# A graph layer on one core: VectorE's drains in the dense pass replaced by semaphores of its own instructions, and the index copies of a sort block moved behind the third transfer of the block before

### What does this kernel compute?

```python
def reference(x, src, dst, ...):
    x = x + gnn(_layernorm(x), src, dst, ...)
    x = x + ffn(_layernorm(x)[None], ...)[0]
    return x

def gnn(h, row, col, ...):            # attention over the edges of each node, 8 heads
    s = jnp.einsum('ehd,ehd->eh', q[row], k[col])
    m = jax.ops.segment_max(s, row, num_segments=n)
    p = jnp.exp(s - m[row])
    attn = p / jax.ops.segment_sum(p, row, num_segments=n)[row]
    out = jax.ops.segment_sum(attn[:, :, None] * v[col], row, num_segments=n)
    return out.reshape(n, HIDDEN) @ Wo + bo
# ffn: the half of the rows with the largest router weight goes through gelu(x w1 + b1) w2 + b2
```

### Which lines change?

On VectorE, the drains of a dense slot go away. In their place the last instruction of a step raises a semaphore (`d_sa`, `d_sb`, `d_inv`, `d_sum2`, `d_rec`), and the step that reads its result waits for it. The steps are put in another order: the means of group j+2 (`d_means`) come ahead of the gain of group j-1 (`d_gain`), the shift (`d_shift`) becomes a step of its own between two additions, and the copy of the gate values (`d_gate`) moves from the start of a slot to behind the second statistics. On GpSimd, the two copies of a block's indices and values into their small buffers (`block_of`) move from the block's start to between the third and the fourth transfer of the block before, into the other buffer; the wait for that buffer's earlier transfers moves with them. One block past the list's end is copied and not sent, so VectorE clears `pos_i` once.

```diff
@@ -591,13 +597,12 @@
             pool.drain().then_inc(consts, 1)
-            def scatter_block(k, u, start, n, count, nth):
-                pool.wait_ge(scat[k][u], count + 16)
+            def block_of(k, u, start, n):
                 pool.tensor_copy(idx_blk[0:n, u, :], pos_i[0:n, ds(start, 4)]).then_inc(copied[k], 1)
                 pool.tensor_copy(pay_blk[0:n, u, :], pay[0:n, ds(start, 4)]).then_inc(copied[k], 1)
-                pool.wait_ge(copied[k], nth * 2 + 2)
-                pool.sem_inc(aside, 1)
-                for c in range(4):
+
+            def scatter_block(k, u, n, columns):
+                for c in columns:
                     pool.indirect_dma_start(lists[k % 2], IDX(ap=idx_blk[0:n, u, c:c + 1], axis=0),
                                             pay_blk[0:n, u, c:c + 1], None,
                                             bounds_check=list_end, oob_is_err=False)\
...
@@ -605,17 +610,27 @@
             def sort_pass(k, n, trips):
                 pool.wait_ge(pos_ready, k + 1)
+                pool.wait_ge(scat[k][0], 16)
+                block_of(k, 0, 0, n)
                 with pool.Fori(0, trips) as i:
                     for u in range(2):
-                        scatter_block(k, u, i * 8 + u * 4, n, i * 64, i * 2 + u)
+                        pool.wait_ge(copied[k], i * 4 + u * 2 + 2)
+                        pool.sem_inc(aside, 1)
+                        scatter_block(k, u, n, range(0, 3))
+
+                        pool.wait_ge(scat[k][1 - u], (i + u) * 64 + 16)
+                        block_of(k, 1 - u, i * 8 + u * 4 + 4, n)
+                        scatter_block(k, u, n, range(3, 4))
                 for u in range(2):
                     pool.wait_ge(scat[k][u], trips * 64 + 16)
                     pool.sem_inc(aside, 1)
+                pool.wait_ge(copied[k], trips * 4 + 2)
+                pool.sem_inc(aside, 1)
                 pool.dma_start(pay[:, :], lists[k % 2].rearrange("(p c) k -> p (c k)", p=P)).then_inc(list_in, 16)
             pool.wait_ge(prefilled, 32)
             pool.wait_ge(ctl_ready, 2)
-            first = pool.value_load(ctl[0:1, 0:1], min_val=1, max_val=LC // 8)
+            first = pool.value_load(ctl[0:1, 0:1], min_val=1, max_val=LC // 8 - 1)
             groups = pool.value_load(ctl[0:1, 2:3], min_val=1, max_val=LC // 8 - 2)
             sort_pass(0, EP, first)
             for k in range(1, 4):
...
@@ -1323,6 +1338,7 @@
             dve.memset(join_r[:, :, :], 0.0)
             dve.memset(ends[:, :, :], 0.0)
             dve.memset(cum[:, :], 0.0)
+            dve.memset(pos_i[:, :], 0)
             dve.wait_ge(edges_in, 32)
...
@@ -1587,14 +1603,22 @@
             def d_stats(j, jj, q, n=G):
                 dve.wait_ge(d_in[q], jj * 16 + 16)
                 for k in range(n):
-                    dve.bn_stats(st_a[:, k, :], xg[:, q, k, 0:D])
+                    last_ = dve.bn_stats(st_a[:, k, :], xg[:, q, k, 0:D])
+                last_.then_inc(d_sa, 1)
+
+            def d_gate(j, q, n=G, ready=None):
+                if ready is not None:
+
+                    dve.wait_ge(d_sb, ready + 1)
+                dve.tensor_copy(gate[:, q, :, 0:n], gate_n[:, :, ds(j * G, n)])
             def d_flags(j, jj, q, u, n=G):
-                dve.tensor_copy(gate[:, q, :, 0:n], gate_n[:, :, ds(j * G, n)])
+
+                dve.wait_ge(d_sa, j + 1)
                 dve.wait_ge(d_hst[u], (j // 2 if isinstance(j, int) else jj * 2 + q // 2) * 16 + 16)
                 dve.tensor_copy(hx[:, u, 0:n, 259], cnt_n[:, ds(j * G, n)])
-            def d_means(u, n=G):
+            def d_means(j, u, n=G):
                 for k in range(n):
                     last_ = dve.bn_aggr(hx[:, u, k, 256:258], st_a[:, k, :])
                 last_.then_inc(d_var, 1)
...
@@ -1602,8 +1626,10 @@
             def d_scale(j, q, u, n=G):
                 dve.wait_ge(d_sd, j + 1)
                 dve.reciprocal(rs[:, u, 0:n], hx[:, u, 0:n, 258])
-                dve.tensor_tensor(sdk[:, q, 0:n], hx[:, u, 0:n, 258], gate[:, q, 1, 0:n], ALU.mult)
-                dve.drain()
+                dve.tensor_tensor(sdk[:, q, 0:n], hx[:, u, 0:n, 258], gate[:, q, 1, 0:n], ALU.mult).then_inc(d_rec, 1)
+
+            def d_shift(j, u, n=G):
+                dve.wait_ge(d_rec, j + 1)
                 dve.scalar_tensor_tensor(nmr[:, u, 0:n], hx[:, u, 0:n, 256], -1.0, rs[:, u, 0:n],
                                          ALU.mult, ALU.mult).then_inc(d_rs, 1)
...
@@ -1616,11 +1642,15 @@
                                              gate[:, q, 0, k:k + 1], xg[:, q, k, 0:D + 2],
                                              ALU.mult, ALU.add).then_inc(d_x1, 1)
-            def d_second(jj, u, n=G):
+            def d_second(j, jj, u, n=G):
                 dve.wait_ge(d_ust[u], jj * 32 + 16)
+                dve.sem_inc(aside, 1)
                 for k in range(n):
-                    dve.bn_stats(st_b[:, k, :], x1[:, u, k, 0:D])
-                dve.drain()
+                    dve.wait_ge(d_x1, j * G + (k + 1))
+                    last_ = dve.bn_stats(st_b[:, k, :], x1[:, u, k, 0:D])
+                last_.then_inc(d_sb, 1)
+
+            def d_means1(j, u, n=G):
                 for k in range(n):
                     last_ = dve.bn_aggr(nt[:, u, k, 0:2], st_b[:, k, :])
                 last_.then_inc(d_var1, 1)
...
@@ -1628,18 +1658,20 @@
             def d_inverse(j, q, u, n=G):
                 dve.wait_ge(d_sd1, j + 1)
                 dve.reciprocal(nt[:, u, 0:n, 2], sd1[:, u, 0:n])
-                dve.tensor_tensor(dot[:, u, 0:n], x1[:, u, 0:n, D + 1], sdk[:, q, 0:n], ALU.mult)
-
-            def d_gain(u, n=G):
+                dve.tensor_tensor(dot[:, u, 0:n], x1[:, u, 0:n, D + 1], sdk[:, q, 0:n], ALU.mult).then_inc(d_inv, 1)
+
+            def d_gain(j, u, n=G):
+                dve.wait_ge(d_inv, j + 1)
                 dve.tensor_scalar(gain[:, u, 0:n], nt[:, u, 0:n, 2], 1.0, None, ALU.add)
                 dve.scalar_tensor_tensor(shift[:, u, 0:n], nt[:, u, 0:n, 0], -1.0, nt[:, u, 0:n, 2],
                                          ALU.mult, ALU.mult).then_inc(d_gs, 1)
-                dve.tensor_tensor(dot[:, u, 0:n], dot[:, u, 0:n], x1[:, u, 0:n, D], ALU.add)
-
-            def d_dots(u, n=G):
+                dve.tensor_tensor(dot[:, u, 0:n], dot[:, u, 0:n], x1[:, u, 0:n, D], ALU.add).then_inc(d_sum2, 1)
+
+            def d_dots(j, u, n=G):
+                dve.wait_ge(d_sum2, j + 1)
                 dve.tensor_tensor(nt[:, u, 0:n, 3], dot[:, u, 0:n], nt[:, u, 0:n, 2], ALU.mult).then_inc(d_dot, 1)
-            def d_slot(i, q, first=False, ahead=G):
+            def d_slot(i, q, first=False, ahead=G, gates=G):
                 j = i * 4 + q
                 u = q % 2
                 nxt = (i + (q + 2) // 4, (q + 2) % 4)
...
@@ -1649,20 +1681,25 @@
                     d_inverse(j - 1, (q + 3) % 4, 1 - u)
                 if ahead:
                     d_flags(j + 2, *nxt, u, ahead)
-                dve.drain()
+                    d_means(j + 2, u, ahead)
                 if not first:
-                    d_gain(1 - u)
-                if ahead:
-                    d_means(u, ahead)
-                dve.drain()
+                    d_gain(j - 1, 1 - u)
+                d_x(j, q, u, first=(isinstance(j, int) and j < 2), which=range(2))
                 if not first:
-                    d_dots(1 - u)
-                d_x(j, q, u, first=(isinstance(j, int) and j < 2), which=range(2))
+                    d_dots(j - 1, 1 - u)
                 if ahead:
                     d_scale(j + 2, (q + 2) % 4, u, ahead)
-                d_x(j, q, u, which=range(2, G))
-                dve.drain()
-                d_second(i * 2 + q // 2, u)
+                d_x(j, q, u, which=range(2, 3))
+                if ahead:
+                    d_shift(j + 2, u, ahead)
+                d_x(j, q, u, which=range(3, G))
+                d_second(j, i * 2 + q // 2, u)
+                if gates:
+                    d_gate(j + 3, (q + 3) % 4, gates, ready=j)
+                else:
+                    dve.wait_ge(d_sb, j + 1)
+                    dve.sem_inc(aside, 1)
+                d_means1(j, u)
             def d_loop(lo, hi):
                 with dve.Fori(lo, hi) as i:
...
@@ -1671,10 +1708,12 @@
             for u in range(2):
                 d_stats(u, 0, u)
+                d_gate(u, u)
                 d_flags(u, 0, u, u)
-                dve.drain()
-                d_means(u)
+                d_means(u, u)
                 d_scale(u, u, u)
+                d_shift(u, u)
+            d_gate(2, 2)
             for q in range(4):
                 d_slot(0, q, first=(q == 0))
             for k in range(1, 4):
...
```

More of the change, by code:

```diff
@@ L402, in gnn_ffn_kernel @@
         d_dot = sem("d_dot")
+        d_sa = sem("d_sa")
+        d_inv = sem("d_inv")
+        d_sum2 = sem("d_sum2")
+        d_rec = sem("d_rec")
+        d_sb = sem("d_sb")
         d_flags0 = sem("d_flags0")
@@ L1764, in _ @@
```

(13 more changed lines are left out.)

### What does the profiler show before the change?

One profiled execution on the slowest core, in us unless ns is written; L12 is line 12 of the kernel. 1 busy time (PEld: TensorE's weight loads), 2 busy tenths in 40 slices (PEclk: granted clock), 3 DMA queues, 4 the chain that ended last, 5 costly groups with the idle time before them and its releaser, 6 DMA issues.

```text
span 3067.9 us, 55493 instructions
## 1 busy us (share of the span) xinstructions
PE 2459.8 (80%) x14688; PEld 1573.3 (51%) x14688; DVE 2237.9 (73%) x6768; ACT 1784.8 (58%) x3557; POOL 1656.0 (54%) x1865
## 2 busy tenths in 40 slices
PE   0475778687786599999999921299999999999997
PEld 0132556465565344544455411166676767676765
DVE  7898889899998679999999926555555555555553
ACT  0497668586786577777777710155555454545452
POOL 2577257374671257777777620255555555555552
PEclk9998999898998799999999955599999999999999
DMA  1101657476575412121112000011111111111111
GB/s 58 35 1 18 203 174 246 164 242 219 191 242 179 154 36 59 54 58 56 55 55 57 28 19 14 18 42 49 49 48 50 47 49 48 48 48 50 46 50 33
DMA packets 151026, 252.63 MB, mean 82 GB/s; under 512 B 55288, under 2 KB 108092, under 8 KB 150970
## 3 DMA queue, kind: packets, MB, share of 16 engines
q1 hardware_dynamic: 86776, 157.89, 15.0%
q0 software_dynamic: 59776, 90.68, 10.9%
q10 hardware_dynamic: 4418, 3.42, 0.4%
HBM read 113.03 MB, written 146.28 MB: 85 GB/s over the span
## 4 chain that ended last, share of the span: by engine, by line
PE 40%; DVE 24%; DVEq 11%; ACT 9%; issue 8%; POOL 4%; DMA 3%; POOLq 0%; ACTq 0%; SPq 0%
PE half L1258 25%; PE sort_ps L1258 8%; DVEq L1802 3%; PE sort_ps L1057 3%; ACT space L830 3%; ACT space L808 2%; POOL list L601 2%; DVE space L1799 2%; ACT space L816 1%; DVE space L1855 1%; PE tp_ps L1267 1%; DVEq L1876 1%; DVE space L1804 1%; DVE space L1887 1%; DMA list<-pay_blk,idx_blk 1%
## 5 line engine op out<-in xcount | busy, mean ns | idle before, releaser
L601 POOL DMA_INDIRECT list<-pay_blk,idx_blk x440 | 464.9, 1057 | 191.9 <-issue 99.2
L1258 PE MATMUL half<-w2s,space 128*128 128x256 f16 x4704 | 536.7, 273 | 0.0
L1086 PE MATMUL half<-wvoe,space 128*128 128x258 f32 x1564 | 433.1, 405 | 120.5 <-ACT space L816 75.6
L1258 PEld LDWEIGHTS half<-w2s,space 128*128 128x128 f16 x4704 | 460.3, 98 | 62.4
L1159 PE MATMUL half<-wqkv_s,space 128*128 128x512 f16 (+1 forms) x1956 | 424.2, 354 | 1.4 <-ACT space L969 1.1
L1086 PEld LDWEIGHTS half<-wvoe,space 128*128 128x128 f32 x1564 | 278.8, 198 | 200.2 <-DVE space L1615 135.8
L723 POOL DMA_INDIRECT out<-space x196 | 195.4, 997 | 272.4 <-DVE space L2229 227.7
L630 POOL DMA_INDIRECT space<-hx_t,space x224 | 258.2, 1153 | 126.1 <-issue 66.4
L997 ACT ACTIVATE space<-half,b1s 128x512 f16<-128x512 f32 x196 | 134.8, 688 | 295.7 <-PE half L1258 287.7
L1258 PE MATMUL half<-space,w1s 128*128 128x512 f16 x1176 | 273.6, 383 | 4.8 <-DVE space L2209 3.9
L1258 PE MATMUL sort_ps<-space,w1s 128*128 128x512 f16 x1176 | 269.9, 379 | 0.0
(11 more groups left out here) (505 smaller groups left out, 4922.6 us busy)
## 6 DMA issues: line engine op xcount, KB each, us to landing
hx_t<-space SPq DMA_DIRECT2D x78, 650.0 KB, 3.3
space<-in_x SPq DMA_DIRECT2D x78, 640.0 KB
out<-space SPq DMA_DIRECT2D x78, 640.0 KB
list<-pay_blk,idx_blk POOLq DMA_INDIRECT x440
out<-space POOLq DMA_INDIRECT x308, 2.4
space<-hx_t,space POOLq DMA_INDIRECT x224
space<-out,space POOLq DMA_INDIRECT x196, 2.8
space<-norm_t,space POOLq DMA_INDIRECT x196, 2.4
```

What stands on the lines that cost most here:

```text
L601: pool.indirect_dma_start(lists[k % 2], IDX(ap=idx_blk[0:n, u, c:c + 1], axis=0), pay_blk[0:n, u, c:c + 1], None, bounds_check=list_end, o ...
L1086: pe.matmul(ps, ht[:, u, k, c * P:(c + 1) * P], wvoe[:, c, :], start=(c == 0), stop=False)
L1258: last_ = pe.matmul(ps, lhs(a), rhs(b), start=(n == 0), stop=(n == len(steps) - 1))
```

### How long did it take before?

| | |
|---|---|
| median of three runs | 3068.36 us (3067.74 to 3070.86) |
| the profiled execution | 3069.56 us, span 3067.9 us |
| mean granted clock of TensorE | 0.928 of full speed |
| busy share of the span | PE 80%, DVE 73%, ACT 58%, POOL 54% |
| dense pass and most of the sort, 290 to 1056 us | DVE busy 676.46 us of 766.00, PE 558.73, ACT 533.66, DMA share 0.60 |
| a full stretch of dense slots, 860 to 900 us | DVE busy 36.72 us of 40.00, PE 33.32, ACT 33.21, DMA share 0.75 |
| edge pass, 1056 to 1840 us | PE busy 680.81 us of 784.00 |
| feed-forward part, 1990 to 3068 us | PE busy 1059.93 us of 1078.00 |

### What did the forecast say?

VectorE and ScalarE together were taken to bind the dense slot; 78 groups x 0.5 us = 39 us off the time before, with the sort staying just ahead, gave 3030 us, range 3014 to 3050 us.

### Did it help?

About level: a run takes 0.21% less time than it did.

The kernel takes 3060.82 us (median of 20 runs, 3051.38 to 3073.86) against 3066.61 us before (median of 20 runs, 3064.17 to 3071.35). The ratio is 0.9979, with a 95% interval from 0.997 to 0.9988: about 6 us faster where 38 were forecast. The runs now spread over 22 us, where they spread over 7 before.

What follows compares the result with a forecast made beforehand.

Steps and rivals of the forecast that it cites:

- The sort step: GpSimd's long sort passes: copies done early save 0.5 us a block, 13 us a pass; waiting for the fourth transfer adds nothing.
- The dense term: VectorE and ScalarE in a dense slot: a shorter reciprocal-to-first-mean stretch saves 0.5 us a slot, 39 us over 78 groups.
- The rival that the forecast named: Sort blocks: landing stretches to 5.5 us, blocks take 6.3 us, VectorE waits 28 us at lists, about 3090 us; slower 0.07.

### Why the forecast of 3030 us missed

**The main cause.** Two waits took back most of the 38 us, about as much each; the forecast had put the first at nothing and had not seen the second. The first comes from the sort half: the copies of a block's indices wait until the fourth transfer of the block before has landed, and beside the dense pass that took up to 7.33 us (the transfer at 799.33), where only 4.8 us are covered. With four small buffers instead of two, where a copy needs only transfers of four blocks back, no copy waits, VectorE waits at no list, and the kernel takes 3047.0 us instead of 3060.8: 13.8 us. The second comes from the dense half: VectorE, now earlier, waits for the rows of x. With the load of x issued ahead of a store, on top of the four buffers, the kernel takes 3034.0 us: 13.0 us more. About 4 us are left to the forecast of 3030 us; the edge pass is some 3 us longer, for a reason that stays open.

In the traced run of the change, the slowest of 20, the first wait is larger than these medians say: 29 copies waited 43.5 us, two of the three long sort passes took 165.1 and 167.3 us instead of 158, and VectorE stood 27.3 us at the lists. The trace with four buffers closes the account: its edge pass starts at 1026.38 us, that of the change at 1053.79 us, 27.41 us later.

**The sort step is one that failed.** The forecast said that a block would save 0.5 us, a pass 13 us, and that the wait for the previous block's last transfer would add nothing, since the transfer lands after 4.04 us and the next three transfers cover 4.8 us. The saving is there: without the wait a block takes 5.30 us instead of 5.94, and a pass 143 us instead of 158. "Nothing is added" was wrong, because 4.04 us was one row of one kind taken for a bound. The trace of the kernel before held the counter-evidence. At the end of its first pass GpSimd loads the list back as soon as the last transfer has landed:

```profile
326.60 1.19 POOL L601 DMA_INDIRECT list<-pay_blk,idx_blk  x1 [0.30 <-issue]
333.09 0.60 POOL L614 DMA_DIRECT2D space<-list  x1 [5.30 <-DMA list<-pay_blk,idx_blk]
```

The last transfer starts at 326.60 and the load of the list at 333.09, 6.49 us later. GpSimd itself needs some 0.57 us of this (at the end of the third pass the chain of waits has the landing at 744.99 and the load at 745.56), so the landing took about 5.9 us, more than the cover. At the ends of the other three passes it took 3.5 to 4.4 us. The landings inside the passes can be had from the times at which the transfers raised their semaphores. For the 78 fourth transfers of the three long passes, one trace of each kernel gives (that of the whole change is its slowest run):

| kernel | landing over 4.8 us | over 6 us |
|---|---|---|
| before | 10 | 1 |
| sort half alone | 23 | 3 |
| dense half alone | 19 | 4 |
| whole change | 30 | 20 |
| whole change with four buffers | 22 | 5 |

So 10 of 78 landings were already beyond the cover before the change. They cost hardly anything there, since a copy needed the landing of the block two back, a whole block later; in the changed kernel each of them holds up the sort. The Trainium skill, "DMA: Bandwidth & Descriptors", section "Queues, rings and completion order", says that a DMA engine takes turns between the queues that have work for it, packet by packet. No view here shows such turns; the trace of the changed kernel agrees in the effect that they would have: from 200 to 280 us, at a DMA share (mean busy share of the 16 DMA engines) of 0.08, fourth transfers land after 2.44 to 2.64 us, and from 600 to 730 us, at a share of 0.79, after 2.12 to 6.82 us.

**Each half was right on the condition that the other kept its pace.** With the dense half alone the kernel took 3062.2 us: the dense sections took 156 us instead of 164, and VectorE waited 24.4 us at the lists of a sort that still took 159 us a pass. With the sort half alone it took 3069.2 us: passes of 151 us for a VectorE that had no waits to lose. The forecast had seen that the two must keep step, and gave the sort 13 us against the dense section's 10; that the copies' wait grows from 17.9 us with the old slots to 43.5 us with the new ones was not foreseen. Denser traffic alone does not explain this growth. Over the three passes the DMA share is 0.73 with the dense half alone and 0.73 to 0.74 with four buffers, about that of the whole change (0.72 to 0.75), but only 4 and 5 landings exceed 6 us there, against 20. They pile up only where the copies wait and the slots are short. That speaks for a rhythm: late copies follow each other at 7.4 to 7.6 us (644.67, 652.10, 659.68), close to a slot's 7.8 us, so a late block may meet the next slot's transfers again. No run moved the rhythm alone, so this is not shown.

**The dense term had the right mechanism and the wrong size.** 0.5 us a slot were forecast, 39 us in all, from ScalarE's wait for the means. From the reciprocal to the first mean 0.44 us pass now, 0.92 before. But with the sort out of the way, by four buffers, a section of 20 slots fell from 163.8 to 157.6 us, so a slot was worth 6.2 / 20 = 0.31 us, since VectorE now comes early enough to wait for the rows of x: 1.8 us in four waits before, 17.7 us in 34 after. The load stands behind a store in SyncE's order, and that store waits for ScalarE's scaling of the rows that the store writes: 44.6 us in 16 slots (800 to 940 us of the changed kernel). With the load issued ahead of that store, and four buffers, a section took 154.4 us, a slot was worth (163.8 - 154.4) / 20 = 0.47 us, and the kernel took 3034.0 us, close to the forecast. So the sum was that of a kernel without these two waits.

**The rival that the forecast named** was the first of these two waits: landing at 5.5 us, blocks of 6.3 us, 28 us at the lists, 3090 us. In the traced run the blocks of the two slow passes took (738.63 - 585.32) / 25 = 6.13 and (936.73 - 779.08) / 25 = 6.31 us from one fourth transfer to the next, and the lists cost 27.3 us. But the landings did not all stretch: half of those in each of the two passes took 4.35 us or less, and the long ones alone made the blocks late. The time did not go to 3090 because this sum took only some 6 us off for shorter slots (3068 + 28 - 3090), while each of the three sections in front of the waits had become 6 to 8 us shorter. What failed here was the weight: 0.07, for a wait with 0.8 us of room.

### What carries over to other kernels?

A wait that is moved to an earlier place is new even if its text is old: price it with the longest time that the trace shows for what it waits for, beside the traffic that will run there, and not with a typical one. Where two chains meet at a hand-over with less than 1 us of slack, half of a change may pay little alone (here no gain for the one half and 5 us for the other), and a faster chain is first of all a test of the other. After a step on VectorE gets shorter, look at the order in one issuing queue: a load behind a store waits for whatever the store waits for.

### What did the runs show that was not expected?

A scatter of 125 or 128 rows of 4 bytes landed 2.44 to 2.64 us after its start at a DMA share of 0.08, and 2.12 to 6.82 us after it at a share of 0.79, beside transfers of 640 KB. The whole change also made the kernel's time uneven: 22 us between the fastest and the slowest of 20 runs, against 7 before. With the sort half alone it was 5 us and with the dense half alone 8 us, from ten runs each, and about 6 us in each of the two kernels with four buffers, from four runs only. Neither half alone showed it; that the copies' wait beside the short slots makes the spread is likely and not shown.
